# Cross-attention and mixture-of-experts kernel: x transposed apart from the mixes, codes of blocks 0-7 from the rank alone, gelu in place in PSUM, four y buffers

### Which function is being tuned?

```python
def xattn(xn, ctx, Wq, bq, Wk, bk):                  # x (4, 256, 256), ctx (4, 256, 128)
    query = einsum('bnc,dc->bnd', ctx, Wq) + bq
    key = einsum('bnc,dc->bnd', ctx, Wk) + bk
    attention = softmax(einsum('bnd,bmd->bnm', query, key), axis=-1)
    return einsum('bln,bmn->blm', xn, attention)

def ffn(x, rw1, rw2, w1, b1, w2, b2):                # 8 experts, 256 -> 1024 -> 256, top 2
    probs = softmax(gelu(x @ rw1) @ rw2)
    wgt, idx = top_k(probs, 2)
    for e in range(8):
        Ye = gelu(x @ w1[e] + b1[e]) @ w2[e] + b2[e]
        Ce = gelu(b1[e]) @ w2[e] + b2[e]
        for k in range(2):
            mask = idx[..., k] == e
            out += any(mask) * wgt[..., k:k+1] * where(mask, Ye, Ce)

x = x + tanh(g_xattn) * xattn(layernorm(x), ctx, ...)
out = x + tanh(g_ffn) * ffn(layernorm(x), ...)       # all float32
```

### What was edited?

Attention: x is transposed into places of its own, with VectorE copying for b = 0, 1 and ScalarE for b = 2, 3, and earlier in the order; the exponentials go to SBUF unscaled, and the transposing product multiplies by a diagonal of 1/sum in place of the identity. The biases of q and k have a semaphore apart. ScalarE makes the high halves of 6 quarters ahead of the choice's exponential, where it made 16. Codes: blocks 0 to 7 take them from the rank in the expert (rank < 128), before any block start is known; the one-hot of 16 choices is made in four instructions of 4 x 128; the other blocks' codes follow behind the first block's products. Gelu writes its PSUM bank in place, which frees SBUF for four y buffers. VectorE makes 12 low halves (11 before), spread over 10 to 31.

```diff
-        DVE_QUARTERS = (7, 13, 14, 15, 16, 17, 18, 22, 25, 28, 31)
+        DVE_QUARTERS = (10, 12, 14, 16, 18, 20, 22, 24, 26, 28, 30, 31)
@@ GpSimd
-            lows(0, 5)
+            lows(0, 2)
             token_low(0)
+            lows(2, 3)
             token_low(1)
-            lows(5, 7)
+            lows(3, 4)
             token_low(2)
             token_low(3)
-            lows(7, 13)
+            lows(4, 9)
             wait(index_ready, 1)
...
@@ ScalarE
-                    e = bank[e_bank[b]][:, L * j:L * j + L]
-                    nc.scalar.activation(e, e, ACT.Exp, bias=nmax[:, 2 * b + j:2 * b + j + 1],
+                    nc.scalar.activation(prob[:, b % 2, j, :], bank[e_bank[b]][:, L * j:L * j + L], ACT.Exp, bias=nmax[:, 2 * b + j:2 * b + j + 1],
...
-            high(11, 16)
-            act.wait_ge(dlg_ready, 1)
+            act.wait_ge(choice_ready, 1)
             nc.scalar.activation(elg[:, :, :], dlg[:, :, :], ACT.Exp).then_inc(elg_ready, 1)
...
-                    last = nc.scalar.activation(hidden[u][:, cc * P:cc * P + P],
-                                                bank[(0 if u == 0 else 6) + half][:, c * P:c * P + P],
-                                                ACT.Gelu, bias=bias)
+                    h = bank[(0 if u == 0 else 6) + half][:, c * P:c * P + P]
+                    last = nc.scalar.activation(h, h, ACT.Gelu, bias=bias)
@@ VectorE
-                    last = nc.vector.tensor_scalar(prob[:, b % 2, j, :], bank[e_bank[b]][:, L * j:L * j + L],
-                                                   rinv[:, 2 * b + j:2 * b + j + 1], None, ALU.mult)
+                    last = nc.vector.tensor_scalar(diag[:, b % 2, j, :], ident, rinv[:, 2 * b + j:2 * b + j + 1],
+                                                   None, ALU.mult)
...
             second_norm(3)
-            low(7)
...
-            for kt in range(TOPK * T):
-                last = nc.vector.tensor_scalar(ohr[:, kt, :], iota16[:, :], r_f[:, kt:kt + 1],
-                                               tokp1[:, kt % T:kt % T + 1], ALU.is_equal, ALU.mult)
-                last.then_inc(onehot_ready, 1)
+            nc.vector.scalar_tensor_tensor(out=oh_first.rearrange("p k t e -> p k (t e)"), in0=rank2, scalar=float(P),
+                                           in1=Etok[:, :, :, :].rearrange("p k t e -> p k (t e)"),
+                                           op0=ALU.is_lt, op1=ALU.mult)
+            FOUR = 4
+            kf = [P, FOUR, P]
+            for k in range(0, TOPK * T, FOUR):
+                nc.vector.tensor_tensor(out=ohr[:, k:k + FOUR, :], in0=iota16[:, :].unsqueeze(1).broadcast_to(kf),
+                                        in1=r16[:, k:k + FOUR].unsqueeze(2).broadcast_to(kf),
+                                        op=ALU.is_equal).then_inc(onehot_ready, 1)
...
+            rest_of_blocks()
...
-                if not isinstance(i, int) or i > 1:
-                    dve.wait_ge(scattered[u], 8 * (i - u))
-                nc.vector.tensor_copy(ysb[:, u, :], bank[4 + u][:, 0:D]).then_inc(y_ready, 1)
+                slot_free(dve, i, u)
+                nc.vector.tensor_copy(ysb[:, y_slot(i, u), :], bank[4 + u][:, 0:D]).then_inc(y_ready, 1)
@@ TensorE
-            pe.wait_ge(in_wqk, 64)
+            pe.wait_ge(in_wqk, 32)
...
-                        last = tr(bank[e_bank[b]][:, L * c + P * j:L * c + P * j + P], prob[:, b % 2, j, P * c:P * c + P], ident)
+                        last = mm(bank[e_bank[b]][:, L * c + P * j:L * c + P * j + P],
+                                  prob[:, b % 2, j, P * c:P * c + P], diag[:, b % 2, j, :], start=True, stop=True)
...
+            def rest_of_codes():
+                pe.wait_ge(rest_ready, 1)
+                for kt in range(TOPK * T):
+                    last = mm(bank[6][:, 0:REST], ohr[:, kt, :], oh_rest[:, kt, :], start=(kt == 0),
+                              stop=(kt == TOPK * T - 1))
+                last.then_inc(codes_done, 1)
```

More of the change, by code:

```diff
@@ L40 @@
 C_TOK = C_BLK + BLOCKS
-C_DUM = C_TOK + T
-C_END = C_DUM + BLOCKS
+C_DUM = C_TOK + TOPK * T
+C_END = C_DUM + N_EXP
 C_ALL = C_END + N_EXP
@@ L95, in flamingo_moe_kernel @@
         rh = qT[:, 0:2 * L].rearrange("p (u n) -> p u n", u=2)
-        early = prob[:, :, :, :].rearrange("p a b n -> p (a b n)")
-        wqk = early[:, 0:2 * C].rearrange("p (a n) -> p a n", a=2)
-        wqkT = early[:, 2 * C:4 * C].rearrange("p (a n) -> p a n", a=2)
+        lnx_flat = lnx[:, :, :].rearrange("p t n -> p (t n)")
+        zrow = lnx_flat[0:N_EXP, 0:D].bitcast(F16)
+        wqk = lnx_flat[:, 2 * D:2 * D + 2 * C].rearrange("p (a n) -> p a n", a=2)
+        wqkT = lnx_flat[:, 3 * D:3 * D + 2 * C].rearrange("p (a n) -> p a n", a=2)
+        xT_of = [lnT[:, 0, :, :], lnT[:, 1, :, :]] + [
+            lnx_flat[:, 2 * D * b:2 * D * b + 2 * D].rearrange("p (c n) -> p c n", c=2) for b in (2, 3)]
+        diag = qT[:, 0:2 * L].rearrange("p (u j n) -> p u j n", u=2, j=2)
         b1r_s = sb("b1r_s", [HC * N_EXP, P], F32)
@@ L197, in flamingo_moe_kernel @@
         iota_b = cst[:, C_BLK:C_BLK + BLOCKS]
-        tokp1 = cst[:, C_TOK:C_TOK + T]
-        dcode = cst[:, C_DUM:C_DUM + BLOCKS]
-        in_cst, in_ctx, in_wqk, in_gate = [sem(n) for n in ("in_cst", "in_ctx", "in_wqk", "in_gate")]
+        tokp1 = cst[:, C_TOK:C_TOK + TOPK * T].rearrange("p (k t) -> p k t", k=TOPK)
+        dcode = cst[:, C_DUM:C_DUM + N_EXP]
+        in_cst, in_ctx, in_wqk, in_bqk, in_gate = [
+            sem(n) for n in ("in_cst", "in_ctx", "in_wqk", "in_bqk", "in_gate")]
         in_x = [sem("in_x0"), sem("in_x1")]
@@ L226, in flamingo_moe_kernel @@
         used_ready = sem("used_ready")
-        scattered = [sem("scattered0"), sem("scattered1")]
+        scattered = [sem(f"scattered{s}") for s in range(4)]
         tr_x, xT_ready, h_done, gelu_done, h_ready, y_done, y_ready = [
@@ L273, in xg_slot, with y_slot, scattered_by, slot_free @@
             return i % 4 if static(i) else u
+        Y_SLOT = (0, 1, 2, 3, 2, 3, 0, 1)
+        def y_slot(i, u):
+            return Y_SLOT[i] if static(i) else u
+        def scattered_by(i, u):
+            if static(i):
+                return scattered[Y_SLOT[i]], 16 * (i // 4 + 1)
+            return scattered[u], 8 * (i - u) - 16
+        def slot_free(engine, i, u):
+            if not static(i):
+                engine.wait_ge(scattered[u], 8 * (i - u) - 32)
+            elif i >= 4:
+                engine.wait_ge(scattered[Y_SLOT[i]], 16)
         def tokens_in(i, u):
@@ L329, in _ @@
                 fetch_w1(jl, u)
-            for u in range(2):
-                sp.wait_ge(scattered[u], 16 * JS)
+            for i in range(JS, NS):
+                sp.wait_ge(*scattered_by(i, i % 2))
             sp.dma_start(cb[0:N_EXP, :], y_table[ZERO_TOKEN:ZERO_TOKEN + N_EXP, :]).then_inc(in_cb, 16)
-            sp.wait_ge(scattered[0], 16 * jl + 16)
-            sp.wait_ge(scattered[1], 16 * odd)
+            sp.wait_ge(scattered[0], 16 * jl - 16)
+            sp.wait_ge(scattered[1], 16 * odd - 32)
             for q in range(T // 2):
@@ L389, in put @@
             def put(i, u):
-                if not isinstance(i, int) or i > 1:
-                    wait(scattered[u], 8 * (i - u))
+                slot_free(pool, i, u)
                 if static(i):
@@ L417, in _ @@
                 gather(i, i % 2)
-            lows(13, 21)
+            lows(9, 13)
             refill(4, 0, 0, 16)
             refill(5, 1, 1, 16)
-            lows(21, 24)
+            wait(index_ready, 2)
+            lows(13, 16)
+            put(0, 0)
             refill(6, 0, 2, 16)
-            wait(index_ready, 2)
-            lows(24, 27)
-            put(0, 0)
+            lows(16, 19)
+            put(1, 1)
             refill(7, 1, 3, 16)
-            lows(27, 28)
-            put(1, 1)
+            lows(19, 23)
+            put(2, 0)
             refill(NS, 0, 4, 32)
-            lows(28, 30)
-            put(2, 0)
+            lows(23, 26)
+            put(3, 1)
             refill(NS + 1, 1, 5, 32)
-            lows(30, QUARTERS)
-            put(3, 1)
+            lows(26, 29)
             put(4, 0)
+            lows(29, QUARTERS)
             put(5, 1)
@@ L477, in _, with project @@
                                  bank[2][:, :].rearrange("c (b j p) -> c b j p", b=2, j=2), ACT.Copy).then_inc(ctxT_a, 1)
-            for h in range(2):
+            def project(h):
                 act.wait_ge(q_done, h + 1)
@@ L531, in second_deviation @@
             def second_deviation(b):
-                deviation(b + 2, rstd2[:, 2 * b:2 * b + 2], mv2[:, 2 * b:2 * b + 2, 1])
+                deviation(b + 3, rstd2[:, 2 * b:2 * b + 2], mv2[:, 2 * b:2 * b + 2, 1])
+            act.wait_ge(in_bqk, 32)
+            project(0)
+            deviation(1, rstd[:, 0:4], mv[:, 0:4, 1])
+            nc.scalar.activation(warm[:, 1:2], eps[:, :], ACT.Exp)
+            act.wait_ge(in_gate, 32)
```

(207 more changed lines are left out.)

195 lines of the change are left out of this document (89 added, 106 removed).

### Where does the old version spend its time?

One profiled execution on the slowest core, in us unless ns is written; L12 is line 12 of the kernel. 1 busy time (PEld: TensorE's weight loads), 2 busy tenths in 40 slices (PEclk: granted clock), 3 DMA queues, 4 the chain that ended last, 5 costly groups with the idle time before them and its releaser, 6 DMA issues.

```text
span 224.3 us, 5212 instructions
## 1 busy us (share of the span) xinstructions
PE 170.5 (76%) x1693; PEld 142.6 (64%) x1694; DVE 137.5 (61%) x311; ACT 98.3 (44%) x236; POOL 121.8 (54%) x185
## 2 busy tenths in 40 slices
PE   6298567647602586999469987899999999989930
PEld 2246455436501336989459876799999999977620
DVE  2057657870198994797977886255555555554365
ACT  0245753573684814868734344044444444423000
POOL 0000085696499477999999986435555555322200
PEclk9769796996555557999997999699999999999975
DMA  6892016333667539469541119346665666650196
GB/s 205 271 380 90 0 47 235 94 98 94 207 207 239 185 110 325 138 213 316 200 140 43 47 33 372 108 169 240 239 242 219 236 231 240 236 197 27 34 316 236
DMA packets 21028, 40.69 MB, mean 181 GB/s; under 512 B 2741, under 2 KB 12047, under 8 KB 21010
## 3 DMA queue, kind: packets, MB, share of 16 engines
q1 hardware_dynamic: 17680, 34.54, 44.0%
q0 software_dynamic: 1872, 4.73, 6.8%
q10 hardware_dynamic: 1458, 1.19, 1.7%
HBM read 23.66 MB, written 4.60 MB: 126 GB/s over the span
## 4 chain that ended last, share of the span: by engine, by line
PE 49%; DVE 17%; POOL 10%; DMA 9%; issue 7%; ACT 5%; ACTq 1%; SPq 0%; DVEq 0%; POOLq 0%
POOL w_lo L358 8%; PE bank L1165 6%; PE bank L1155 6%; PE bank L1156 6%; PE bank L1154 5%; PE bank L1167 5%; PE bank L1166 5%; PE bank L1028 5%; DMA bqk<-in_L_xattn_bk 3%; DVE prob L804 3%; PE bank L1047 2%; DMA stage<-in_L_ffn_w 2%; DMA stage<-y_table 2%; POOL probT L380 1%; DVE w_lo L626 1%
## 5 line engine op out<-in xcount | busy, mean ns | idle before, releaser
L358 POOL TENSOR_TENSOR w_lo<-stage,w_hi 128x256 bf16<-128x256 f32 x84 | 60.7, 754 | 36.1 <-ACT w_hi L468 35.8
L585 ACT ACTIVATE lnx<-bank,b1T 128x128 f32<-128x128 f32 x152 | 43.3, 368 | 62.8 <-PE bank L1156 61.9
L1165 PE MATMUL bank<-w_hi,cf 128*128 (+1 forms) x152 | 42.3, 278 | 6.7 <-DVE lnT L846 6.6
L1167 PE MATMUL bank<-w_hi,lnT 128*128 (+1 forms) x152 | 42.2, 278 | 0.0
L1166 PE MATMUL bank<-w_lo,cf 128*128 (+1 forms) x152 | 42.2, 277 | 0.0
L844 DVE CAST cf<-lnx 128x512 f16<-128x512 f32 x38 | 24.6, 647 | 26.1 <-ACT lnx L585 25.6
L468 ACT ACTIVATE w_hi<-stage 128x1024 f16<-128x1024 f32 x32 | 33.2, 1056 | 11.5 <-DMA stage<-in_L_ffn_w 11.5
L1154 PE MATMUL bank<-cfT,stage 128*128 128x128 f16 x176 | 34.6, 222 | 0.0
L1156 PE MATMUL bank<-cfT,stage 128*128 128x128 f16 x176 | 34.6, 222 | 0.0
L1155 PE MATMUL bank<-cfT,stage 128*128 128x128 bf16 x176 | 34.5, 221 | 0.0
L846 DVE TENSOR_TENSOR lnT<-lnx,cf 128x512 bf16<-128x512 f32 x38 | 28.8, 758 | 1.3
(11 more groups left out here) (175 smaller groups left out, 318.1 us busy)
## 6 DMA issues: line engine op xcount, KB each, us to landing
stage<-in_L_ffn_w SPq DMA_DIRECT2D x32, 512.0 KB, 4.1
stage<-w_hi SPq DMA_DIRECT2D x12, 512.0 KB, 2.9
stage<-w_lo SPq DMA_DIRECT2D x12, 512.0 KB, 3.7
stage<-y_table SPq DMA_DIRECT2D x8, 256.0 KB, 4.4
xs<-in_x SPq DMA_DIRECT2D x2, 512.0 KB, 8.5
out<-stage SPq DMA_DIRECT2D x4, 256.0 KB, 2.5
cf<-in_ctx SPq DMA_DIRECT2D x1, 512.0 KB, 4.5
x_table<-cfT ACTq DMA_DIRECT2D x2, 256.0 KB, 2.6
```

Source lines behind the costliest of these rows:

```text
L358: last = nc.gpsimd.tensor_tensor(out=w_lo[:, q, n:n + PIECE], in0=stage[:, q % RING, n:n + PIECE], in1=w_hi[:, q, n:n + PIECE], op=ALU.sub ...
L585: last = nc.scalar.activation(hidden[u][:, cc * P:cc * P + P], bank[(0 if u == 0 else 6) + half][:, c * P:c * P + P], ACT.Gelu, bias=bias)
L1165: mm(o, h_hi[:, u, c, :], w2_hi[:, ex, 1, c, :], start=(c == 0), stop=False)
L1167: last = mm(o, h_lo[:, u, c, :], w2_hi[:, ex, 1, c, :], start=False, stop=(c == HC - 1))
```

### How long did it take before?

| | before |
|---|---|
| median of 3 runs | 226.09 us (225.96 to 229.28) |
| profiled execution | 226.25 us, span 224.3 us |
| PE busy | 170.5 us (76%) |
| DVE / ACT / POOL busy | 137.5 / 98.3 / 121.8 us |
| mean granted TensorE clock | 0.861 of full |
| DMA | 40.69 MB, mean 181 GB/s |

### What did the forecast say?

No one engine was taken to bound the kernel: a serial chain to the first gather, blocks 0 to 7 during weight splitting, then full TensorE. 226.1 - 14 - 7 = 205, stated as 206 us, range 200 to 215.

### What happened to the run time?

The kernel now needs 10.5% more time.

The changed kernel takes 250.59 us (median; 248.53 to 251.27) against 226.74 us for the kernel before (225.19 to 229.28): 1.105 times, 95% interval 1.1005 to 1.1095. It is slower by 24 us.

A forecast was written before the change was run, and what follows sets the result against it.

The forecast's parts named there:

- First expert product at 72 us, 14 us earlier: Chain ahead of the first gather: router, one-hots, block-start arithmetic, biases and attention shortened, 14 us off the 86.1 us start.
- the four one-hot instructions: Ahead of the first gather: four instructions at 2 to 2.5 us replace most of sixteen at 5.9 us, saving 3.5 us.
- Blocks 0 to 7 in 55 us from the first product to the eighth y copy, 7 us less than before: Early blocks, 62 us before: GpSimd's 11 low halves (33 us), refills and puts (about 20 us) put the eighth copy at 127 us.
- full blocks pass in 5.1 us later on: Later blocks of the kernel before: each full block said to pass in 5.1 us, against the slower blocks 0 to 7.
- Four y buffers take a wait away: Blocks 0 to 7: y copies no longer wait for puts held between GpSimd's low halves, about 3 us a quarter.
- The way to no gain: ten more high halves between the gelus, 2 us each, 226 us: ScalarE in blocks 0 to 7: ten more quarters split there, stretch 20 us longer; chance of within 2% 0.05.
- The rest unchanged: After the eighth y copy: later blocks and the last sum stay as they are.

### Why was the prediction wrong?

The forecast was 206 us and faster with a chance of 0.92; the measured time is 250.59 us, 1.105 times the kernel before.

The main cause is a loop of waits through the programs of three engines. In the turn of block i VectorE makes the low half of a weight quarter whose high half ScalarE makes only behind the first gelu half of block i + 2 (quarter 18 in turn 0, 22 in turn 1, 24, 28 and 30 in turns 2 to 4). Behind it in VectorE's program stands the second split of block i + 1 (the high and low parts of its second gelu half), without which TensorE gets through only half of block i + 2. So in each turn TensorE runs half a block, waits for gelu, high half, low half, y copy and split one after the other, and runs the other half: y copies 12.5 to 14.7 us apart, where before they were 7.2 on average. TensorE's wait for splits went from 6.6 to 31.8 us. Shown: with the low halves one block later, nothing else, the changed kernel took 225.73 us, 25 us less. With ScalarE's high halves one block earlier, which cuts the same loop at its other end, it took 230.19 us. The loop put into the kernel before made that one 1.047 times as long. With only GpSimd's writes of y (puts) moved behind more of its low halves the changed kernel still took 250.34 us.

The Trainium skill, PSUM — Partial Sum Buffer, section Engine vs sequencer instructions, has the queues of ScalarE, VectorE and GpSimd as strictly first in, first out, with matmuls in program order. The trace agrees: VectorE stood 3.3 us at quarter 22's low half, with block 1's y copy and block 2's split behind it, and did them right after.

Point by point:

- *First expert product at 72 us, 14 us earlier.* Right in sum: 72.8 us, before 86.1. One term was too hopeful: the four one-hot instructions took 4.1 us together (2 to 2.5 estimated). In exchange more was gained ahead of them: the first codes were ready at 60.7 us, before at about 79.5. But GpSimd was busy with low halves until 67.1 us and issued the first gather at 67.3, so 6.6 us of the codes' lead never reached the gather.
- *Blocks 0 to 7 in 55 us from the first product to the eighth y copy, 7 us less than before.* This is the step that failed. It took 99.9 us (72.8 to 172.75). It was worked out as GpSimd's load, 33 us of low halves and about 20 us of refills and puts, as if an engine's load set the stretch. GpSimd was in fact idle for 38 us, waiting for y, and what set the stretch was the order of VectorE's low halves against ScalarE's high halves, which the prediction does not look at. (It has full blocks pass in 5.1 us later on; in the trace of the kernel before they take 5.5. Its sum does not use that.)
- *Four y buffers take a wait away.* The wait for scatters is gone from VectorE's list of waits. It was worth little: 3.1 us in three waits before.
- *The way to no gain: ten more high halves between the gelus, 2 us each, 226 us.* It named the right place, that the moved high halves meet the gelus, but the wrong mechanism and size. There are eight more of them (20, before 12), and one took ScalarE 1.06 us, so its load rose by 8.5 us. With all 20 kept there and VectorE's low halves one block later the 25 us came back; it is not ScalarE's load.
- *The rest unchanged.* Right: 76.3 us from the eighth y copy to the end, before 76.1.

A second error would have remained without the loop. The 14 us of earlier start were carried to the end of the kernel in full. With VectorE's low halves one block later and GpSimd's puts moved behind more of its low halves the kernel took 223.7 us, 0.991 times the kernel before. The first product came just as early, at 72.4 us, but the eighth y copy only at 145.2: of 13.7 us of lead 3 were left. The last piece of GpSimd's low halves starts at 129.3 us there, before at 129.0: at the first gather 9 quarters had their low halves, where before the change it was 13, so the lead of the tokens met weights that had no lead. TensorE waited 7.5 us for GpSimd's low halves there. Besides, in the changed kernel, 6.5 us pass between the end of the first products of block 0 (77.4 us) and the start of its second ones (84 us), in which VectorE makes indices, the table of experts and a low half before the first split. How much of the lost 10.7 us each of the two holds was not tried apart.

### What carries over to other kernels?

Where work is filled in between the stages of a pipeline on several in-order engines, write for each filled-in piece which block it waits for on the producer's side and which block stands behind it on the consumer's: if the first is later than the second, the pipeline closes into a ring, whatever the loads. Of the two cures, moving the producer's piece forward can run into a ring of buffers: with the high halves one block earlier ScalarE stood 11.1 us for weights that had not landed, and the kernel took 230.19 us, where the low halves one block later gave 225.73. The profile's sign is busy times that stay put or fall while the span grows, all engines in bursts, and a chain of waits that repeats with the block. A shorter path to the first product is worth only what the slower of the streams that meet there gains: ask the weights, too, when they will be ready.

### What did the runs show of the hardware that was not expected?

The waits cost twice over. In the turn of block 1, where TensorE stood 6.4 us in the middle of its products, the mean granted clock was 0.66 of full from 96.3 us to the hole and 0.63 from 113 to 119 us, behind it, so a part of the other products ran at 1.2 GHz. Over each of the four slow turns it was 0.74 to 0.76, where the kernel before had 0.93 from its first to its eighth y copy; later blocks at 2.4 GHz passed in 5.5 us each. An equality test against a broadcast row, 128 x 512 in fp16, took 0.90 to 1.15 us an instruction: four of them 4.1 us, against 5.9 us for sixteen of 128 x 128, a gain of 1.8 us where a fourfold cut in instructions suggested more.

The gelu written in place in PSUM took 342 ns a piece (368 from PSUM to SBUF). Of the split that reads it there, the first part, a copy to fp16, took longer: 688 ns on average in the later blocks, where it had been 454 from SBUF. The second part, a subtraction, took the same, 691 and 694 ns. The later blocks still passed in 5.5 us each, as before, so this cost no time there.
